# A four-layer graph network on one core: message product split between VectorE and GpSimd, last layer's activation moved to the front of its step

**Trace summary.** How to read it: one execution, slowest core, us unless ns; L and a number is a source line. 1 busy time by engine, 2 the same in 40 slices (tenths; PEclk the granted TensorE clock), 3 DMA queues, 4 the chain that set the end, 5 groups by cost and what they waited for, 6 DMA issues and landing times. The chain is left out here.

```text
span 7177.8 us, 148829 instructions
## 1 busy us (share of the span) xinstructions
PE 5735.2 (80%) x41705; PEld 4142.3 (58%) x41705; DVE 6147.0 (86%) x7354; ACT 3082.0 (43%) x5027; POOL 4973.6 (69%) x4763
## 2 busy tenths in 40 slices
PE   5677667766774799997999799979987868768886
PEld 3333333333332466665888588768866757746664
DVE  8999999999998777776999699879977868767886
ACT  4566666666664233333444344444430000045553
POOL 8877777777776566666777677777776767756665
PEclk8888888898887899998999899989998989989998
DMA  4444444444445333333544354444533323312221
GB/s 131 130 153 152 153 157 156 154 154 152 156 156 153 78 100 98 100 98 81 117 117 113 83 117 117 103 94 117 117 92 56 66 47 65 63 33 44 44 44 32
DMA packets 830636, 752.14 MB, mean 105 GB/s; under 512 B 311020, under 2 KB 575747, under 8 KB 830304
## 3 DMA queue, kind: packets, MB, share of 16 engines
q1 hardware_dynamic: 451696, 346.83, 19.2%
q10 hardware_dynamic: 239904, 314.25, 12.5%
q0 software_dynamic: 138960, 90.12, 9.4%
HBM read 429.71 MB, written 320.93 MB: 105 GB/s over the span
## 5 line engine op out<-in xcount | busy, mean ns | idle before, releaser
L663 POOL DMA_INDIRECT xg<-node_table,idx x3264 | 3119.1, 956 | 1384.9 <-issue 884.8
L965 PE MATMUL psum<-kw_sb,arena 128*128 128x256 f32 x6528 | 1820.8, 381 | 0.0
L917 PE MATMUL psum<-arena 128*128 128x144 bf16 x22032 | 1512.0, 227 | 223.0 <-DVE arena L1239 165.0
L917 PEld LDWEIGHTS psum<-arena 128*128 128x128 bf16 x22032 | 1418.0, 98 | 358.5 <-issue 164.9
L1282 DVE TENSOR_REDUCE arena<-arena 128x64 f32<-128x1024 f32 x1020 | 1233.4, 1209 | 207.8 <-PE psum L935 207.5
L1273 DVE TENSOR_TENSOR arena<-psum,xg 128x1024 f32<-128x1024 f32 x1020 | 1237.0, 1213 | 178.9 <-PE psum L966 94.9
L965 PEld LDWEIGHTS psum<-kw_sb,arena 128*128 128x128 f32 x6528 | 1003.6, 191 | 387.7 <-issue 98.8
L544 POOL DMA_INDIRECT xg<-in_x_rep,idx x816 | 918.1, 1125 | 243.6 <-issue 200.1
L1110 DVE TENSOR_TENSOR_SCAN arena<-arena 128x512 f32<-128x512 f32 x816 | 1022.3, 1313 | 33.5 <-POOL arena L555 33.4
L770 ACT ACTIVATE arena<-arena,con 128x384 bf16<-128x384 f16 x1224 | 663.4, 604 | 811.2 <-DMA arena<-src_key 810.5
L852 PE MATMUL psum<-arena,wa_sb 128*128 128x512 f32 x816 | 593.9, 869 | 519.0 <-DVE arena L1086 505.2
(11 more groups left out here) (202 smaller groups left out, 6423.3 us busy)
## 6 DMA issues: line engine op xcount, KB each, us to landing
softmax_sums<-arena ACTq DMA_DIRECT2D x204, 1024.0 KB, 5.8
arena<-edge_hidden SPq DMA_DIRECT2D x612, 256.0 KB
arena<-start_mask SPq DMA_DIRECT2D x204, 256.0 KB, 4.0
xg<-node_table,idx POOLq DMA_INDIRECT x3264
edge_hidden<-arena ACTq DMA_DIRECT2D x204, 256.0 KB
running_sums<-arena ACTq DMA_DIRECT2D x714, 64.0 KB
arena<-src_key SPq DMA_DIRECT2D x408, 96.0 KB
arena<-src_key SPq DMA_DIRECT2D x204, 160.0 KB
```

The source lines that it names most:

```text
L663: pool.indirect_dma_start(xg3[:, b, k * F:(k + 1) * F], None, tables[p], bass.IndirectOffsetOnAxis(ap=idx3[:, b, k:k + 1], axis=0)).then_i ...
L917: last = te.matmul(ps_g(p, b, k), hot[b][:, (j * m + k) * P:(j * m + k + 1) * P], xs[part][:, j * GF:(j + 1) * GF], start=(j == 0 and part ...
L965: te.matmul(o, hb[q][:, k * P:(k + 1) * P], kw3_sb[:, :], start=True, stop=False)
```

**Starting point.**

| what | value |
| --- | --- |
| time, median of 3 runs | 7181.15 us (7175.34 to 7183.57) |
| time of the profiled execution | 7179.62 us |
| span of the profiled execution | 7177.8 us |
| DVE busy | 6147.0 us (86%) |
| PE busy | 5735.2 us (80%) |
| POOL busy | 4973.6 us (69%) |
| ACT busy | 3082.0 us (43%) |

**Reference program.**

```python
# layer 0: softmax over the edges of a node, for each of 16 x 16 channels
w_m = (efeat @ W_msg + b_msg).reshape(E, in_f, -1)      # efeat: E x 16
w_a = (efeat @ W_attn + b_attn).reshape(E, in_f, -1)
h_src = feat[src][:, :, None]
e1 = w_m * h_src                                        # the message product
e2 = w_a * h_src
seg_max = segment_max(e2, dst)
ex = exp(e2 - seg_max[dst])
attn = ex / segment_sum(ex, dst)[dst]
ft = segment_sum(e1 * attn, dst).sum(axis=1)
...
# layer 3: a 16 x 16 matrix for each edge, from 6 edge features
w = (relu(efeat @ W1 + b1) @ W2 + b2).reshape(E, 16, 16)
msg = einsum('ei,eio->eo', h[src], w)
agg = segment_sum(msg, dst)                             # then mean, relu, batch norm
```

**Modification.** In the softmax layer VectorE makes the first 512 columns of the message product and GpSimd the other 512. GpSimd reads a copy of those message weights that ScalarE makes from PSUM in SBUF. The two weight matrices, each 17 rows of input in two halves, are laid into four groups of 32 rows of one 128 x 128 tile; the edge features are held four times, on 128 rows, and each of the four matmuls uses one row group instead of all 128 rows. The edge features loaded per chunk grow from 17 to 128 rows, and two zeroing steps go.

In the last layer `relu3` is put ahead of `hots_apart` in ScalarE's list, and the lags of the other stages on TensorE, VectorE and SyncE are raised.

```diff
 SyncE, softmax layer
-                sp.dma_start(e16[q][0:D16 + 1, :], ef16[:, bass.ds(c * CH, CH)]).then_inc(a_e16[q], 16)
+                sp.dma_start(e16[q], ef16[:, bass.ds(c * CH, CH)]).then_inc(a_e16[q], 16)
...
 GpSimd, softmax layer
+            def half_e1(c, b, r):
+                q = b % 2
+                pool.wait_ge(a_half, c + 1)
+                pool.wait_ge(a_xr, c + 1)
+                if started(c, 2):
+                    pool.wait_ge(a_be, c - 1)
+                pool.nop(nofuse=True)
+                g.tensor_tensor(e1[q][:, CH:2 * CH], wm_h[q], xr[q], ALU.mult).then_inc(a_e1h, 1)
...
-            pipeline(pool, [(gather0, 0), (weigh, 4), (split_ef, 4), (side, 0), (find_near, 5)], lead=20)
+            pipeline(pool, [(gather0, 0), (weigh, 4), (half_e1, 3), (split_ef, 4), (side, 0), (find_near, 5)], lead=20)
...
 ScalarE, softmax layer
+            def copy_half(c, b, r):
+                act.wait_ge(a_wm, c + 1)
+                if started(c, 2):
+                    act.wait_ge(a_e1h, c - 1)
+                s.copy(wm_h[b % 2], ps_wm[:, CH:2 * CH]).then_inc(a_half, 1)
...
-            pipeline(act, [(copy_x, 0), (carry, 1), (exps, 1), (copy_rows, 2)], lead=8)
+            pipeline(act, [(copy_x, 0), (carry, 1), (exps, 1), (copy_half, 0), (copy_rows, 2)], lead=8)
...
 TensorE, softmax layer (project)
                 if started(c, 1):
                     pe.wait_ge(a_d, c)
-                for h in range(2):
-                    last = te.matmul(ps_wa[:, h * CH:(h + 1) * CH], wa_sb[:, h * HALF:(h + 1) * HALF], e16[q], start=True, stop=True)
-                last.then_inc(a_wa, 1)
-                if started(c, 1):
                     pe.wait_ge(a_e1, c)
-                for h in range(2):
-                    last = te.matmul(ps_wm[:, h * CH:(h + 1) * CH], wm_sb[:, h * HALF:(h + 1) * HALF], e16[q], start=True, stop=True)
+                    pe.wait_ge(a_half, c)
+                for k, out_ap in enumerate((ps_wa[:, 0:CH], ps_wa[:, CH:2 * CH], ps_wm[:, 0:CH], ps_wm[:, CH:2 * CH])):
+                    at = slice(k * 32, (k + 1) * 32)
+                    last = te.matmul(out_ap, w4_sb[at, :], e16[q][at, :], start=True, stop=True)
+                    if k == 1:
+                        last.then_inc(a_wa, 1)
                 last.then_inc(a_wm, 1)
...
 VectorE, softmax layer (front)
-                v.tensor_tensor(e1[q].rearrange("p (h n) -> p h n", h=2), ps_wm.rearrange("p (h n) -> p h n", h=2), x_cols, ALU.mult)\
-                 .then_inc(a_e1, 1)
+                v.tensor_tensor(e1[q][:, 0:CH], ps_wm[:, 0:CH], xr[q], ALU.mult).then_inc(a_e1, 1)
...
 last layer: SyncE, ScalarE, TensorE, VectorE
-                if p == 1 or p == L3:
+                if p == 1:
                     stages += [(load_m6, 1, None)]
+                elif p == L3:
+                    stages += [(load_m6, 2, None)]
...
-            half_steps(act, [(hots_apart(L3), 0, 0), (relu3, 2, None), (copy_y(L3), 10, 0), (hots(L3), 1, 0), (store_y(L3), 11, 0)])
+            half_steps(act, [(relu3, 2, None), (hots_apart(L3), 0, 0), (copy_y(L3), 12, 0), (hots(L3), 1, 0), (store_y(L3), 13, 0)])
...
-                    half_steps(pe, [(hidden3, 1, None), (weights3, 2, None), (gather, 0, 0), (turn_out, 8, 0), (turn_in, 6, 1)])
+                    half_steps(pe, [(hidden3, 2, None), (weights3, 3, None), (gather, 2, 0), (turn_out, 10, 0), (turn_in, 8, 1)])
...
+                elif p == L3:
+                    half_steps(dve, [(scale, 4, None), (pick, 2, None), (message, 4, None), (scan, 8, 1)])
                 elif hots_by_act(p):
                     half_steps(dve, [(scale, 2, None), (pick, 0, None), (message, 2, None), (scan, 6, 1)])
```

More of the change, by code:

```diff
@@ L141, in started, with gnn_resnorm @@
     return not isinstance(c, int) or c >= n
-def gnn_resnorm(nc, x, x_rep, src_t, src_p, dst_row, dst_next_row, dst_before_row, src_row, dst_last, dst_after, tile_last, dst_tile, node_no, ef16, ef6, w_attn, w_msg,
+def gnn_resnorm(nc, x, x_rep, src_t, src_p, dst_row, dst_next_row, dst_before_row, src_row, dst_last, dst_after, tile_last, dst_tile, node_no, ef16, ef6, w_edge,
                 w1, kw2, kb2, kw3, kb3, l3w2, node_w, node_b, eps, consts, out):
@@ L198, in gnn_resnorm @@
         ones = sb("ones", [P, P])
-        wa_sb = sb("wa_sb", [P, W])
-        wm_sb = sb("wm_sb", [P, W])
+        w4_sb = sb("w4_sb", [P, HALF])
         w1_f = sb("w1_f", [R6, 2 * KD])
@@ L239, in gnn_resnorm @@
         e1 = [take(2 * CH) for _ in range(2)]
+        wm_h = [take(CH) for _ in range(2)]
         dd = [take(2 * CH) for _ in range(2)]
@@ L255, in gnn_resnorm @@
         at_sum = 2 * TPC * SW
-        at_exp = at_sum + 4 * 2 * CH + 6 * CH + 4 * (CH + 1) + 4 * 2 * CH
+        at_exp = at_sum + 4 * 2 * CH + 6 * CH + 4 * (CH + 1) + 4 * 2 * CH + 2 * CH
         at_rel = at_exp + 4 * 2 * CH
@@ L327, in gnn_resnorm @@
         edges_loaded, x_loaded = sem("edges_loaded"), sem("x_loaded")
-        zeroed, xn_made, consts_made = sem("zeroed"), sem("xn_made"), sem("consts_made")
+        xn_made, consts_made = sem("xn_made"), sem("consts_made")
         start_made, start_stored = sem("start_made"), sem("start_stored")
@@ L355, in gnn_resnorm @@
         a_carry, a_d = sem("a_carry_ready"), sem("a_d_ready")
+        a_half, a_e1h = sem("a_half_copied"), sem("a_e1_half_ready")
         a_rel, a_ab = sem("a_rel_ready"), sem("a_ab_ready")
@@ L391, in _ @@
             sp.dma_start(con[:, :], consts).then_inc(l0_loaded, 16)
-            sp.dma_start(wa_sb[:, :], w_attn).then_inc(l0_loaded, 16)
-            sp.dma_start(wm_sb[:, :], w_msg).then_inc(l0_loaded, 16)
+            sp.dma_start(w4_sb[:, :], w_edge).then_inc(l0_loaded, 16)
             sp.dma_start(last_tile[:, :], tile_last).then_inc(find_loaded, 16)
@@ L457, in store_ef @@
                                  .rearrange("(p n) -> p n", p=P), ef_p[k]).then_inc(ef_stored, 16)
-            sp.wait_ge(zeroed, 1)
             pipeline(sp, [(load_idx0, 0), (load_l0, 4), (load_others, 4), (turn_ef, 4)], lead=8)
@@ L551, in weigh @@
                 pool.wait_ge(a_e1, c + 1)
+                pool.wait_ge(a_e1h, c + 1)
                 if started(c, 2):
@@ L835, in _ @@
         def _(pe):
-            pe.wait_ge(l0_loaded, 16 * 3)
+            pe.wait_ge(l0_loaded, 16 * 2)
             def project(c, b, r):
@@ L1027, in _ @@
             done = linker(setup_chain, 0)
-            for q in range(2):
-                done(v.memset(e16[q], 0.0), False)
             done(v.memset(mm[0][:, :, 0:1], NEG), False)
@@ L1033, in _ @@
             done(v.memset(votes[:, 1:2], 0.5))
-            dve.sem_inc(zeroed, 1)
             dve.wait_ge(ends_loaded, 32)
@@ L1052, in _ @@
             dve.sem_inc(spare_made, 1)
-            dve.wait_ge(l0_loaded, 16 * 3)
+            dve.wait_ge(l0_loaded, 16 * 2)
             def front(c, b, r):
@@ L1440 @@
         'node_no': np.arange(NPAD, dtype=np.float32),
-        'ef16': padded(a['edge_attr_16']), 'ef6': steps(padded(a['edge_attr_6'])),
-        'w_attn': full(outer_first(with_bias(a['L0_gnn_W_attn'], a['L0_gnn_b_attn']))),
-        'w_msg': full(outer_first(with_bias(a['L0_gnn_W_msg'], a['L0_gnn_b_msg']))),
+        'ef16': np.tile(np.concatenate([padded(a['edge_attr_16']), np.zeros((31 - D16, EP), np.float32)], axis=0), (4, 1)),
+        'ef6': steps(padded(a['edge_attr_6'])),
+        'w_edge': np.concatenate([np.pad(outer_first(with_bias(w, b))[:, h * HALF:(h + 1) * HALF], ((0, 31 - D16), (0, 0)))
+                                  for w, b in ((a['L0_gnn_W_attn'], a['L0_gnn_b_attn']), (a['L0_gnn_W_msg'], a['L0_gnn_b_msg']))
+                                  for h in range(2)], axis=0),
         'w1': np.tile(np.concatenate([with_bias(a['L1_gnn_kW1'], a['L1_gnn_kb1']),
```

**Outcome.** The edit hardly moved the run time (+0.24%).

The changed kernel takes 7193.35 us (median of 15 runs, 7190.03 to 7197.74), the kernel before 7177.43 us beside it: a ratio of 1.0024, with a 95% interval of 1.0016 to 1.0032. It is slower by a quarter of a per cent. The two halves of the change went opposite ways. Each layer after the first begins with one copy of the node features on VectorE, so the first and last start of that copy cut the trace into stages.

A forecast was written before the change was run, and what follows sets the result against it. VectorE was taken to bound the softmax layer, GpSimd about level after the change; in the last layer VectorE and TensorE would be nearly full. 7181 - 95 - 70 = 7016 us; predicted 7015, between 6955 and 7100 us.

The forecast's parts named there:

- VectorE sets the softmax layer's pace: Softmax layer: VectorE sets the pace at 10.64 us per chunk; halving its message product saves some 0.55 us per chunk, 113 us.
- GpSimd has 1.88 us of slack per chunk: Softmax layer: GpSimd waits 1.88 us per chunk; half a product more, about 1.37, leaves 0.5 us at the old period.
- GpSimd becomes the second limit: Softmax layer: the shorter period takes GpSimd's remaining slack, leaving it about level with VectorE; gain 0.46 us per chunk, 95 us.
- The strongest way to the other side: Softmax layer: GpSimd's half product costs 2.73 us, setting 11.49 us per chunk, 173 us more; time near 7285 us; slower: chance 0.08.
- The chance of 0.08 for a slower kernel: Whole kernel: slower with chance 0.08, against 0.88 for faster by over 0.2% and 0.04 for within 0.2%.
- The row groups take load off TensorE: Softmax layer: row groups take load off TensorE, which is waiting anyway; no gain in time counted.
- The larger edge loads have more than a chunk of time to land: Softmax layer: the larger edge-feature loads have more than a chunk of time to land; no cost counted.
- Activation first breaks a loop in the last layer: Last layer: activation before key distances, with loads and TensorE further apart, saves about 0.7 us a step, 70 us over 102.

**Why the prediction was wrong.**

The forecast was 7015 us, 6955 to 7100, from a gain of 95 us in the softmax layer and 70 us in the last one. The kernel took 7193.35 us, 0.24% more than before. The main cause: in the softmax layer GpSimd's work came to lie on VectorE's scans, and the two engines do not run these side by side. Over the layer VectorE's scans for the two sums of the softmax took 1209.0 us where they had taken 1022.3, 187 us more for the same 816 scans. A spare GpSimd product of 128x512 per chunk, added to the kernel before, cost 292 us when it stood beside those scans and 29 us when it stood beside VectorE's operations with an input in PSUM.

The Trainium skill, SBUF — State Buffer, section "Who interferes with whom", states this rule: a VectorE instruction with two inputs in SBUF contends with a GpSimd instruction that reads SBUF; the page's summary of rules adds that the second to issue blocks until the first has finished. The traces agree for these scans: a scan that met two products of 2.36 and 1.27 us was held, and four scans took 8.04 us instead of 4.90; GpSimd's small cast, which meets scans in the changed kernel, took 1.22 us in the median instead of 0.28.

Point by point:

- *VectorE sets the softmax layer's pace, and half of the product saves it about 0.55 us per chunk.* Right. The product went from 1197 to 664 ns, 0.53 us, 109 us over 204 chunks. In three of four chunks the gain is there: 10.24 us instead of 10.64.
- *GpSimd has 1.88 us of slack per chunk, and half a product more, about 1.37 us, fits.* This step failed. The size of the product was right, 1.27 us. What was wrong is to add up GpSimd's time over the whole chunk, as if any idle time of it would do and its other work would keep its length. Of a chunk of about 10.2 us some 4.8 are VectorE's scans, and where GpSimd's products met these, one held the other. Before the change GpSimd's elementwise work stood almost wholly beside the other 5.9 us: the weighting product of 2.73 us and, every fourth chunk, four small operations of 1.35 us together. After it that part of the chunk was 5.4 us long, and GpSimd's products began 2.1 us into it, when the four gathers were done; 3.6 us of products filled the rest. So the small operations fell on scans and took 4.55 us; the gathers slid, the products met the next scans, and that chunk took 13.35 us. The mean came to 11.03 us. In GpSimd's own time per chunk, from 500 to 2000 us: 1.27 us for the half product, 0.80 more for the small operations and 0.64 more for the gathers (1286 instead of 1127 ns each), 0.36 less for the weighting product. That is 2.35 us more, where 1.88 were idle.
- *"GpSimd becomes the second limit, about level with VectorE, and I count 0.46 us per chunk, 95 us."* GpSimd did run out of waiting time: its wait for the exponentials fell from 265.2 to 2.4 us between 500 and 2000 us. But the layer lost 98 us. The sum on VectorE's side: 109 us of product saved, 187 us of scans held, 25 us more of waiting for the weighting product (58.1 instead of 33.4 us), which makes 103 us lost.
- *The strongest way to the other side: GpSimd's half product is slowed by running beside VectorE to 2.73 us, and sets the pace at 11.49 us.* It had the right pair of engines and was near in size, 2.73 us more on GpSimd where the trace has 2.35. But the half product was not what grew: it took 1.27 us in the median and never more than 2.18. VectorE's scans, GpSimd's small operations and some of its gathers did. The chance of 0.08 for a slower kernel was too low, given that the trace before already had the sign: the same 128x112 GpSimd cast took 276 ns in the median and 1232 at most, and the gathers 955 ns and at times 1.8 us.
- *The row groups take load off TensorE, which is waiting anyway.* Right, and the lower clock that came with them cost nothing: with all 128 rows in each of these matmuls the granted clock was 0.88 instead of 0.64 from 400 to 2200 us, and the time was 7193.04 us.
- *The larger edge loads have more than a chunk of time to land.* Not always: from 500 to 2000 us TensorE waited 71.9 us for them, about 2.1 us in every fourth chunk. In the long chunk of the timeline the weight matmuls were done at 1219.17 us all the same, well before VectorE, still at its scans, began on them at 1224.84.
- *Activation first breaks a loop in the last layer, worth half of VectorE's 1.46 us of idle time per step, 70 us.* Right. 0.77 us remain, the layer gained 80 us in the trace, and alone on the kernel before this part made it 71 us faster (ratio 0.9902).

That GpSimd was merely overloaded, short of time through its work alone, does not hold. At the lengths its operations had before the change, it would have needed an estimated 10.64 - 1.88 + 1.27 = 10.03 us per chunk, less than VectorE's 10.24. And with the four small operations on VectorE instead, it waited 2.29 us per chunk and the kernel still took 7190.45 us, since now VectorE's cast stood still while GpSimd's product ran, 2309 ns instead of 235. With these operations left out altogether, on either engine, the kernel took 7023.12 us, 143 less than the kernel before beside it, and the softmax layer ended at 2306.4 us, 69 us earlier than before. So with GpSimd's two products almost clear of the scans most of the 95 us counted for this layer is there, though with 0.34 us per chunk of GpSimd's work left out.

What stays open: whether it is the two inputs in SBUF that make the scans exclusive. The runs show that the scans with both inputs in SBUF and GpSimd's products hold each other, and that VectorE's operations with one input in PSUM are not held. The nearest case is the scan for the running maximum, of the same size and with one input in PSUM, which lies beside the same products: all 408 of these took 1256 to 1287 ns in the changed kernel, 1255 to 1286 before. Its operations are others, though (a sum and a maximum, not a product and a sum); the same scan with only its input moved to PSUM was not tried. Nor did any run show why some gathers beside the scans take longer and others do not.

**What to carry to other kernels.**

Idle time of GpSimd is no slack in itself. Before moving elementwise work from VectorE to GpSimd, mark which of VectorE's operations read both inputs from SBUF, and count only the time beside the others; then look at what else GpSimd must do there, rare operations above all, since one slip in four chunks undid the gain of the other three. Look for the sign in the minimum, median and maximum of one kind of instruction: being held shows as a longer duration, not as idle time, so the page of the profile calls the engine busy: VectorE stood at 86% of the span before and after.

**What the runs showed of the hardware that was not expected.**

- A held VectorE instruction can be tiny and lose much: a cast of 128x112 took 2309 ns beside GpSimd's 2.4 us product, and a cast of the same size 235 ns just after the products. The held cast has one input, in SBUF. The Trainium skill, SBUF — State Buffer, "Who interferes with whom", says that a cast can enter a mode that takes the shared ports as well; no run here shows the mode.
- GpSimd's gathers, 0.95 us each in the median, took 1.7 to 1.9 us at times beside the scans, in the kernel before too; their mean rose from 1127 to 1286 ns.
- With the row groups TensorE did the four weight matmuls of a chunk in 2.09 us in one chunk and 1.14 in the next, and was busy 952 us instead of 1272 between 400 and 2200 us. The mean granted clock there fell from 0.87 to 0.64, a mix of the full 2.4 GHz and the half, 1.2 GHz; the transposes went from 280 to 422 ns. Here that time was idle anyway.
